# The expert stage with its down product three blocks behind instead of two

## What was changed

The down product of a block is issued three blocks behind. Its inputs eh_hi and eh_lo go from two slots to six, three for each of two groups in turn; within a group a slot is taken again after three blocks. The PSUM side (gate, up and product, two banks each) and the numbers OUT_AT and IN_AT stay. The old group's sum is read, and its last down product issued, one block later, as both follow DOWN_LAG.

```diff
--- before.py
+++ after.py
@@ -88,7 +88,7 @@
 
 
 
-DOWN_LAG = 2
+DOWN_LAG = 3
 
 
 ROUTE_AT, WEIGHTS_AT = 4, 5
@@ -352,9 +352,7 @@
         row_buffers(1)
         silu = own("silu", [P, 2, GTOK])
         gated = own("gated", [P, 2, GTOK])
-        own("space4", [P, 2, GTOK])
-        eh_hi = own("eh_hi", [P, 2, GTOK], F32R)
-        eh_lo = own("eh_lo", [P, 2, GTOK], F32R)
+        own("space4", [P, 6, GTOK])
         moe_t = own("moe_t", [P, GTOK])
         mres = own("mres", [P, GT, DIM])
         mraw = own("mraw", [P, GT, 6])
@@ -363,6 +361,8 @@
         mrstd = own("mrstd", [P, GT])
         mcen = own("mcen", [P, GT, DIM])
         final = [own(f"final{n}", [P, GT, DIM]) for n in range(2)]
+        eh_hi = own("eh_hi", [P, 2 * DOWN_LAG, GTOK], F32R)
+        eh_lo = own("eh_lo", [P, 2 * DOWN_LAG, GTOK], F32R)
         phase.close()
 
         turn_a, turn_b = bank[:, 0, :], bank[:, 1, :]
@@ -467,6 +467,10 @@
 
             return (i.off * BLOCKS + p) % 2
 
+        def held_slot(i, p):
+
+            return (i + p // BLOCKS).slot(2) * DOWN_LAG + p % BLOCKS % DOWN_LAG
+
         def block_real(i, p):
             return i.reg is not None or 0 <= i.off * BLOCKS + p < GROUPS * BLOCKS
 
@@ -1100,9 +1104,9 @@
             def hidden_high(i, p):
 
                 act.wait_ge(mx["h"], blocks(i, p))
-                if block_real(i, p - 2):
-                    act.wait_ge(mx["down"], blocks(i, p - 2))
-                act.activation(eh_hi[:, block_slot(i, p), :], eh_ps[:, block_slot(i, p), :], ACT.Copy).then_inc(mx["hhi"], 1)
+                if p % BLOCKS >= DOWN_LAG:
+                    act.wait_ge(mx["down"], blocks(i, p - DOWN_LAG))
+                act.activation(eh_hi[:, held_slot(i, p), :], eh_ps[:, block_slot(i, p), :], ACT.Copy).then_inc(mx["hhi"], 1)
 
             def expert_act(i):
                 if i.real:
@@ -1507,7 +1511,8 @@
                             if IN_AT[1] <= p < IN_AT[1] + ROUTE_STEPS:
                                 route(i + 1, p - IN_AT[1])
                         dve.wait_ge(mx["hhi"], blocks(i, p))
-                        dve.tensor_tensor(eh_lo[:, at, :], eh_ps[:, at, :], eh_hi[:, at, :].bitcast(F32), ALU.subtract).then_inc(mx["hlo"], 1)
+                        dve.tensor_tensor(eh_lo[:, held_slot(i, p), :], eh_ps[:, at, :], eh_hi[:, held_slot(i, p), :].bitcast(F32),
+                                          ALU.subtract).then_inc(mx["hlo"], 1)
                 else:
                     last_rows(n, 0)
                     last_rows(n, 1)
@@ -1883,7 +1888,7 @@
 
             def expert_down(i, p):
 
-                at, b = block_slot(i, p), p % BLOCKS
+                at, b = held_slot(i, p), p % BLOCKS
                 pe.wait_ge(mx["hlo"], blocks(i, p))
                 parts(acc_ps, e_down_hi[:, b, :], e_down_lo[:, b, :], eh_hi[:, at, :], eh_lo[:, at, :],
                       b == 0, b == BLOCKS - 1).then_inc(mx["down"], 1)
```

## The computation

```python
flat = hidden_states.reshape(-1, d)
logits = flat @ gate_w.T
scores = jax.nn.sigmoid(logits)
topk_w, topk_i = _group_topk(scores)            # 4 of 8 groups, then 8 of 32 experts
topk_w = topk_w / jnp.clip(topk_w.sum(axis=-1, keepdims=True), 1e-12)
combine = jnp.zeros((T, E), flat.dtype).at[jnp.arange(T)[:, None], topk_i].add(topk_w)

def body(acc, expert):
    wg, wu, wd, w = expert
    h = jax.nn.silu(flat @ wg.T) * (flat @ wu.T)
    return (acc + w[:, None] * (h @ wd.T), None)
out, _ = jax.lax.scan(body, jnp.zeros_like(flat), (expert_gate, expert_up, expert_down, combine.T))
shared = jax.nn.silu(flat @ shared_gate_w.T) * (flat @ shared_up_w.T) @ shared_down_w.T
out = out + shared
...
x = _layernorm(x + ffn(x), axis=-1)
```

## Baseline

| | before |
|---|---|
| median of 3 runs | 1180.66 us (1180.48 to 1182.59) |
| profiled execution | 1183.94 us |
| its span | 1182.2 us |
| PE busy | 1105.9 us (94%) |
| DVE busy | 865.2 us (73%) |
| POOL busy | 755.2 us (64%) |
| ACT busy | 700.1 us (59%) |
| 1010 to 1050 us: PE / DVE / ACT / POOL busy | 38.95 / 29.56 / 25.08 / 23.44 us |
| 1010 to 1050 us: granted TensorE clock | 1.00 |

### One profiled run, no edit

How to read it: one execution, slowest core, us unless ns; L and a number is a source line. 1 busy time by engine, 2 the same in 40 slices (tenths; PEclk the granted TensorE clock), 3 DMA queues, 4 the chain that set the end, 5 groups by cost and what they waited for, 6 DMA issues and landing times.

```text
span 1182.2 us, 22468 instructions
## 1 busy us (share of the span) xinstructions
PE 1105.9 (94%) x7000; PEld 962.8 (81%) x7000; DVE 865.2 (73%) x2561; ACT 700.1 (59%) x1302; POOL 755.2 (64%) x811
## 2 busy tenths in 40 slices
PE   4899999999999999999999698998899999999996
PEld 3799989998998999899998587787677777877774
DVE  3778778777877877887878566675577777677764
ACT  3566666656666666666665545545566566656653
POOL 5778778777877877787876243441266556555664
PEclk8999999999999999999999899999999999999998
DMA  8400000010000000000000111111123333333431
GB/s 247 97 1 1 1 28 2 1 29 2 2 1 28 2 1 28 2 2 1 1 2 1 34 48 27 32 48 28 47 101 117 119 110 117 110 118 107 121 108 61
DMA packets 43771, 57.06 MB, mean 48 GB/s; under 512 B 6856, under 2 KB 20112, under 8 KB 43664
## 3 DMA queue, kind: packets, MB, share of 16 engines
q1 hardware_dynamic: 43664, 55.74, 15.8%
HBM read 46.80 MB, written 2.62 MB: 42 GB/s over the span
## 4 chain that ended last, share of the span: by engine, by line
PE 66%; DVE 15%; issue 6%; POOL 4%; ACT 3%; DMA 2%; SPq 1%; DVEq 0%; POOLq 0%; ACTq 0%
PE bank L1685 14%; PE bank L1542 9%; PE bank L1544 9%; PE bank L1543 8%; PE bank L1537 5%; PE bank L1675 4%; PE bank L1759 4%; PE bank L1661 3%; DVE bank L1499 3%; POOL gated L859 3%; DVE hmax L1373 2%; PE bank L1653 2%; DVE eh_lo L1510 2%; PE bank L1706 2%; PE bank L1749 1%
## 5 line engine op out<-in xcount | busy, mean ns | idle before, releaser
L859 POOL TENSOR_TENSOR gated<-silu,spread 128x512 f32<-128x512 f32 x128 | 165.0, 1291 | 130.7 <-ACT silu L1115 106.6
L716 POOL TENSOR_TENSOR y_lo<-y,y_hi 128x512 fp32r<-128x512 f32 x96 | 122.6, 1277 | 117.3 <-ACT y_hi L911 117.3
L1685 PE MATMUL bank<-w,hid 128*128 128x128 f32 x1536 | 186.8, 275 | 2.0 <-DVE hid L1173 1.4
L1685 PEld LDWEIGHTS bank<-w,hid 128*128 128x128 f32 x1536 | 178.9, 192 | 3.4 <-DVE hid L1173 2.2
L918 ACT ACTIVATE leaky<-bank 128x512 f32<-128x512 f32 x192 | 114.7, 598 | 88.8 <-PE bank L1544 81.6
L1510 DVE TENSOR_TENSOR eh_lo<-bank,eh_hi 128x512 fp32r<-128x512 f32 x136 | 93.4, 687 | 67.2 <-ACT eh_hi L1105 66.7
L1173 DVE TENSOR_TENSOR hid<-bank,leaky 128x512 f32<-128x512 f32 x192 | 129.6, 679 | 2.3 <-ACT leaky L918 1.9
L909 ACT ACTIVATE y<-bank,ln_cols 128x512 f32<-128x512 f32 x96 | 75.2, 784 | 83.1 <-PE bank L1537 81.7
L1115 ACT ACTIVATE silu<-bank 128x512 f32<-128x512 f32 x136 | 81.3, 598 | 68.7 <-PE bank L1544 66.8
L1542 PE MATMUL bank<-y_hi,w_hi 128*128 128x512 f32 x240 | 104.6, 436 | 10.8 <-POOL y_lo L716 4.4
L1105 ACT ACTIVATE eh_hi<-bank 128x512 fp32r<-128x512 f32 x136 | 81.3, 598 | 49.9 <-DVE bank L1499 46.3
(11 more groups left out here) (254 smaller groups left out, 3143.3 us busy)
## 6 DMA issues: line engine op xcount, KB each, us to landing
spread<-comb_rows SPq DMA_DIRECT2D x256, 128.0 KB, 2.9
q_stack<-qp_hi SPq DMA_DIRECT2D x64, 64.0 KB, 2.0
q_stack<-qp_lo SPq DMA_DIRECT2D x32, 64.0 KB, 2.0
out_x<-final SPq DMA_DIRECT2D x8, 256.0 KB, 2.8
w_in<-in_L_attn_w SPq DMA_DIRECT2D x6, 256.0 KB, 2.5
w<-in_L_attn_w SPq DMA_DIRECT2D x6, 256.0 KB, 3.4
ctx_rows<-in_ctx SPq DMA_DIRECT2D x1, 512.0 KB, 11.6
comb_rows<-comb_t SPq DMA_DIRECT2D x8, 64.0 KB, 1.6
```

What stands on the lines that cost most here:

```text
L716: pool.tensor_tensor(lo[:], y[:], hi[:].bitcast(F32), ALU.subtract).then_inc(s_lo, 1)
L859: pool.tensor_tensor(gated[:, at, :], silu[:, at, :], spread[:, p % SPREADS, :], ALU.mult).then_inc(mx["gated"], 1)
L1685: ins = pe.matmul(res_ps[:, t, :], hid[:, c, t * P:(t + 1) * P], w_2[par(n3)][:, c, :], start=(c == 0), stop=(c == FC - 1))
```

## On the chip

The kernel now needs 0.94% less time.

Over seven timed executions of each, the changed kernel took 1175.38 us (1169.88 to 1180.11) and the kernel before 1183.39 us (1180.48 to 1187.91). The ratio is 0.9906, 95% interval 0.9882 to 0.9930: 11.1 us faster by the ratio, 8.0 us by the medians.

A forecast was written before the change was run, and what follows sets the result against it. TensorE was taken to set the pace in the expert stage, with VectorE the near rival. 8.8 + 1 - 2 = about 8 us off 1180.7 gave 1172.7 us, 8 times in 10 between 1168.0 and 1178.0.

The forecast's parts named there:

- The main cause: Expert stage: with a lag of three TensorE asks for eh_lo about 2.1 us later, so its 6.2 us of waits vanish.
- The handing over of the accumulator one block later: Rival's part: output transposes and VectorE's residual late by about 0.4 us a group; 1184 us, slower by over 0.2% 0.04.
- what the waits cost: TensorE's 16 waits for eh_lo: 6.2 us idle plus 0.16 us each, 8.8 us to be gained.
- the first group 1 us: Waits in the first group, outside the window of the listed waits: about 1 us more to be gained.
- the wait for comb: TensorE's transposes of comb still wait for VectorE's routing: some 0.3 us a group lost again.
- what comes back: Waits replacing the old ones, at comb's transposes and little before up: about 2 us in all.
- the rival that TensorE would only swap one wait for the other: VectorE's chain already carries the group, so eh_lo's wait moves before up; 1184 us, slower by over 0.2% 0.04.
- 11.8 us of idling: VectorE's product idles this long, mostly for gated as TensorE began late; VectorE could give it when again slower.
- first term: The 8.8 us put down for TensorE's 16 waits for eh_lo in seven groups.

## Afterwards

### Why the prediction was right, and where a step of it was not

**The main cause, as forecast.** With the down product two blocks behind, TensorE came to it before its input eh_lo, which VectorE makes, was there, and stood. It lost 12.6 us so in six groups (9.38 us before the down product and 3.22 us on the matmul behind each wait). With the lag of three it loses none there and 2.33 us before up; the difference, 10.3 us, is what the six groups gained, 9.7 us, to within 0.6 us. Nine traces (the kernel before, the changed one and seven variants) agree that a group costs TensorE 38.1 to 38.2 us plus these waits. The slots that came with the lag bring nothing: with them and the old lag the kernel measured 1.0026 (0.9994 to 1.0059) of before and 40.24 us a group.

**Where the waits came from.** In each of the six groups they stood in blocks 9, 10, 11 and 13 of 17, never at the group's edge. Between its products VectorE does the routing of the next group there. With these routing steps left out, the step from lag two to lag three shortened a group by 0.53 us instead of 1.61. The remaining 0.53 us lies in blocks 9 and 10, where the kernel without routing at lag two still waits; the timeline has ScalarE's two table loads of 1.28 us around the sigmoid just ahead of them, and eh_lo then waits for ScalarE's eh_hi; that the loads are the cause was read from this order, not tried. With the long lag in blocks 9 to 13 alone, 0.92 us a group was gained.

**The forecast of no change elsewhere held.** The handing over of the accumulator one block later, named as the danger, cost nothing: in the six groups all of TensorE's waits of after stand before up, and with the long lag everywhere but in blocks 9 to 13 the group was 0.31 us shorter, not longer.

**Mis-sized: what the waits cost.** The forecast took the 16 listed waits of a window of 280 us, with 6.2 us of idle time, and added 0.16 us to each, 8.8 us for seven groups. One of the 16, 0.74 us, was of another kind, at the end of the stage. Distances between starts have 24 waits in six groups where the list has 15: the list leaves short ones out, since a matmul's record (0.39 us) is longer than the distance to the next start (0.23 us), and a wait shows only beyond that. And the matmul behind a wait starts 0.31 to 0.35 us after it instead of 0.23; this 0.1 us was not in the sum. The measured term is 12.6 us for six groups. For the first group 1 us was put down; it came out 1.6 us shorter, with what came back already taken off. The last group came out 0.4 us shorter.

**Failed: the wait for comb.** TensorE transposes comb, the routing weights that VectorE has ready at the end of its routing. The forecast put TensorE there some 0.3 us before comb would be ready (its own times, 1043.61 and 43.4, give 0.2), and took VectorE's routing to end when it did before. The transposes do not wait: in the changed kernel comb is ready 0.53 to 0.69 us ahead of them. The step chosen, a product of two SBUF operands just ahead of comb, went from 1.18 to 1.32 us to 0.55 to 0.70 us in the six groups, with no edit to it. Before, GpSimd had this beside it:

```profile
1041.75 1.30 POOL L859 TENSOR_TENSOR gated<-silu,spread 128x512 f32<-128x512 f32 x1 [1.15 <-ACT silu L1115]
```

Here chosen began 0.13 us after the start of gated and ended 0.15 us after its end (1041.75 + 1.30 = 1043.05, 1041.88 + 1.32 = 1043.20); in the changed kernel it began 0.75 us into gated and again ended 0.16 us behind it. It waits GpSimd out, and VectorE's and GpSimd's steps now meet later in gated. The Trainium skill, page "SBUF — State Buffer", section "Who interferes with whom", says that a VectorE instruction with two inputs in SBUF contends with a GpSimd instruction that reads SBUF, that the shared port pair is an exclusive lock, and that the order of issue decides who blocks. The traces agree: chosen, issued second, ended 0.15 us behind gated in each of the six groups before, to within 0.02 us, and with one input it took 0.28 us in the middle of a gated product.

That collision made the wait of block 13. With chosen reading one input at lag two (which leaves out its product with the scores) this wait was gone, and a group was 39.51 us, 0.69 us shorter; the same at lag three changed nothing (38.59 us both). So the lag's 1.61 us is 0.69 us of this collision's cost and 0.92 us that does not need it. The 0.92 us may still hold a part of a smaller collision of the same kind, two blocks earlier: the product masked took 0.58 to 0.77 us before and 0.48 to 0.59 us after, where the first group's, with no gated beside it, took 0.29. No run took that one away alone. Whether a chosen of 1.3 us would be hidden at lag three as well stays open. For the transposes of comb alone, the 0.53 to 0.69 us that comb is early is about the 0.6 us or more that it would need; no run kept chosen long at that lag.

**Right in size by accident: what comes back.** The forecast had 2 us for the waits that would take the old ones' place, mostly at comb. It was 2.33 us in six groups, all of it before up, where TensorE waits for the product two blocks before; the rival that TensorE would only swap one wait for the other thus had 2.33 of 12.6 us. The forecast also counted on VectorE to give its 11.8 us of idling before the product, put down to TensorE's late start; it gave 3.5 us, and 8.3 us stayed without any wait for eh_lo.

The under-sized first term left the sum of 8 us below the 11.1 us of the ratio (8.3 to 14.0) and the 11.7 us of the stage in the two traces. The 8.0 us between the medians fit it better than that. The forecast started from 1180.66 us for the kernel before, which came out at 1183.39 us over seven executions. A base 2.7 us too low and, by the ratio, a gain 3.1 us too small pull the forecast time in opposite directions; that 1172.7 us lies near the measured 1175.38 us owes something to this luck.

### What to carry to other kernels

Where an engine that works in order takes up a product some blocks behind, these runs suggest choosing the lag by the chain's length plus the longest extra work that an engine of the chain does in between, not by the chain alone. Here the plain chain fitted into two blocks (no wait in 13 of 17), and the 4 waits beside the routing cost 2.1 us a group. Buffers alone do not help when the order is what binds; move the order, then read which wait is next (here up, for a product with two banks). Size the waits of an engine with overlapping records from the distances between starts: the idle times listed here left out more than a third of the waits (15 of 24 listed) and the late matmul behind each.

### What the runs showed of the hardware

**A VectorE step whose length depends on when it starts.** The same 128x128 product of two SBUF operands, chosen, took 0.29 us in the first group's routing, where GpSimd had nothing beside it, 0.55 to 0.70 us in the changed kernel and 1.18 to 1.32 us before, ending each time 0.13 to 0.16 us after GpSimd's gated product. A median of a group of instructions hides this; the timeline of both engines shows it.

**Table loads without a drain.** Before, ScalarE's timeline around the sigmoid (start, duration):

```profile
1028.83 0.60 ACT L1105 ACTIVATE eh_hi<-bank 128x512 fp32r<-128x512 f32 x1 [0.34 <-DVE bank L1499]
1029.45 1.28 ACT L1093 ACT_TABLE_LOAD   x1
1030.74 0.28 ACT L1093 ACTIVATE score<-bank 128x128 f32<-128x128 f32 x1
1031.04 1.28 ACT L1115 ACT_TABLE_LOAD   x1
1032.33 0.60 ACT L1115 ACTIVATE silu<-bank 128x512 f32<-128x512 f32 x1
```

A switch took 1.31 us from the end of one activation to the start of the next one (1029.43 to 1030.74). The Trainium skill, page "ScalarE: Activation LUTs", section "What ACT_TABLE_LOAD costs", has the same 1283 ns for the load and a drain of about 1380 ns beside it, 2.66 us in all; in this trace no such drain stands between the instructions, and the measured 1.31 us decides.

**A half-rate stretch that some executions have.** The granted clock ahead of the expert stage, in windows of after (the clock is the number before the last two):

```profile
820.00:830.00 10.00, 6.45 (x36) 5.36 (x34) 5.23 (x6) 3.46 (x7) 0.00 (x0) 0.85 0.00 1
830.00:840.00 10.00, 9.22 (x37) 8.23 (x37) 2.21 (x4) 3.59 (x7) 0.00 (x0) 0.50 0.01 2
```

and of the kernel with the long lag in blocks 9 to 13:

```profile
820.00:830.00 10.00, 5.92 (x32) 4.96 (x30) 5.33 (x6) 2.93 (x5) 0.00 (x0) 0.83 0.00 1
830.00:840.00 10.00, 8.88 (x59) 8.08 (x60) 4.67 (x19) 7.02 (x11) 0.71 (x2) 1.00 0.01 2
```

At 830 to 840 us the first ran at 1.2 GHz and did 37 matmuls, the second at 2.4 GHz and did 59, with the same TensorE program there, after a stretch with TensorE busy 6.45 and 5.92 of 10 us. The kernel before had 6.54 us there and kept 1.00 in the next window, so this busy time alone does not tell the two apart. In the five traces with 0.50 in this window comb's first transposes came at 848.6 to 851.3 us, in the four with 1.00 at 841.4 to 845.8 us. It may be a source of a part of the 10 to 11 us by which executions of one kernel differ; that was not tried, and what starts it stays open. Group lengths, taken behind it at a granted clock of 1.00, told kernels apart by 0.1 us where total times could not.
